# Expert chunks of 256 columns, cut from a stream of whole batches

## The diff under test

A chunk now takes 256 columns of the stream of its expert, in which batches lie one behind the other at a pitch of 64 (experts 0 and 3) or 43 columns (experts 1 and 2). A batch may straddle two chunks; both then copy it and add it, each the part that it holds. Two short chunks replace the four: one of 4 batches of expert 1 (172 columns), one of 2 batches of expert 0, 1 of expert 3 and 1 of expert 2 (128 + 64 + 43 columns). In the second, each of the three parts has matmuls and activations of its own. The expert, list positions and offsets of each chunk are worked out on 64 partitions and brought into the table by a DMA. A chunk has 11 copies on GpSimd (3 + 4 of 43 columns and 4 of 21) and 11 adds on VectorE (4 of 64 columns and 7 of 43); those that a chunk doesn't need read or write spare columns.

```diff
-BS = 3 * SEG
+BS = NT
-SLOTS = 11
-RC = SLOTS * SEG
-KEPT = (3, 2, 2, 3)
-LEAD = (9, 4, 4, 9)
+WIDE, NARROW = NT, NT - HEAD
+PITCH = (WIDE, NARROW, NARROW, WIDE)
+LEADS = (((1, 4),), ((0, 2), (3, 1), (2, 1)))
+NLEAD = len(LEADS)
+NWIDE, NNARROW = CH // WIDE, (CH + 2 * NARROW - 2) // NARROW
...
+            for n in range(NB + 1):
+                chunks = -(-max(0, PITCH[e] * (n - AHEAD[e])) // CH)
...
+NRMIN, NR = chunk_counts()
...
 def hidden(...)
-                        out = ps1[j][:, k * size:(k + 1) * size]
+                        for x, at, width in parts or ((e, 0, size),):
+                            out = ps1[j][:, k * size + at:k * size + at + width]
...
-                hidden(r + R0, e, lambda xp, db: xs[:, parity, 2 * xp + db, 0:RC], RC)
+                hidden(r + R0, e, lambda xp, db, at, width: xcols[:, parity, 2 * xp + db, at:at + width])
...
+            sp.wait_ge(chunks_known, 1)
+            sp.dma_start(tab[0:1, 0:NR * ROW].rearrange("o (r k) -> o r k", k=ROW), rowi[0:NR, :]).then_inc(chunks_in, 16)
...
+            def add_slots(r, parity):
+                dve.load(at_regs, tab[0:1, bass.ds(r * ROW + 2, 3)])
...
+                dve.load(wide_regs, atab[0:1, bass.ds(wides, NWIDE)])
+                dve.load(narrow_regs, atab[0:1, bass.ds(narrows, NNARROW)])
+                dve.wait_ge(y_taken, r + (NLEAD + NS1 + 1))
+                dve.wait_ge(y_free, r + NLEAD)
+                for j, address in enumerate(wide_regs):
...
+                    i = one_add(address, y, wides + j, WIDE)
+                i.then_inc(wide_added, 1)
+                dve.wait_ge(wide_added, r + 1)
...
+                for j, address in enumerate(narrow_regs):
+                    y = moved(window, place + (j * NARROW + YM - XM))
+                    i = one_add(address, y, narrows + j, NARROW)
+                i.then_inc(y_free, 1)
...
 def stage_columns(r, parity)
+                for j in range(NWIDE, NNARROW):
+                    nc.gpsimd.tensor_copy(moved(front, places[j]), X[:, :, bass.ds(cols[j], NARROW)])
+                for j in range(NWIDE):
+                    i = nc.gpsimd.tensor_copy(moved(back, places[j] + beside),
+                                              X[:, :, bass.ds(cols[j] + NARROW, HEAD)])
+                i.then_inc(x_half_staged, 1)
+                pool.wait_ge(x_half_staged, r + 1)
+                for j in range(NWIDE):
+                    i = nc.gpsimd.tensor_copy(moved(front, places[j]), X[:, :, bass.ds(cols[j], NARROW)])
+                i.then_inc(x_staged, 1)
```

More of the change, by code:

```diff
@@ L45, with chunk_counts, lead_parts @@
 SEG = NT - 2 * HEAD
-BS = 3 * SEG
+BS = NT
 CB = CH // NT
-SLOTS = 11
-RC = SLOTS * SEG
-KEPT = (3, 2, 2, 3)
-KEPT0 = (0, 0, 1, 0)
-LEAD = (9, 4, 4, 9)
[L53 to L61, removed]
+WIDE, NARROW = NT, NT - HEAD
+PITCH = (WIDE, NARROW, NARROW, WIDE)
+SKIP = (0, 0, HEAD, 0)
+LEADS = (((1, 4),), ((0, 2), (3, 1), (2, 1)))
+NLEAD = len(LEADS)
+AHEAD = tuple(sum(n for part in LEADS for x, n in part if x == e) for e in range(E))
+NWIDE, NNARROW = CH // WIDE, (CH + 2 * NARROW - 2) // NARROW
+NONE_AT = NWIDE
+REGION = -(-(NB + NNARROW) // (4 * 2)) * 8
+LIST_AT = tuple(NONE_AT + REGION * e for e in range(E))
+NLIST = NONE_AT + REGION * E
+NONE_NARROW = LIST_AT[1] + NB
+ROW = 5 + NNARROW
+NCNT = NB * WIDE // CH
+SPARE = max(NWIDE * WIDE, NNARROW * NARROW)
+COLS = TOK + SPARE
+XLAST = (NB - 1) * NT + HEAD
+XC = XLAST + WIDE + 1
+XM, YM = NARROW + 1, NARROW
+XP, YP = CH + NARROW + 3, CH + NARROW + 2
+XA = 2 * DB * XP + XM
+def chunk_counts():
+    low, high = {0: 0}, {0: 0}
+    for e in range(E):
+        least, most = {}, {}
+        for taken in low:
+            for n in range(NB + 1):
+                chunks = -(-max(0, PITCH[e] * (n - AHEAD[e])) // CH)
+                least[taken + n] = min(least.get(taken + n, TOK), low[taken] + chunks)
+                most[taken + n] = max(most.get(taken + n, 0), high[taken] + chunks)
+        low, high = least, most
+    return low[2 * NB], high[2 * NB]
+NRMIN, NR = chunk_counts()
+def lead_parts(n):
+    parts, at = [], 0
+    for e, batches in LEADS[n]:
+        parts.append((e, at, PITCH[e] * batches))
+        at += PITCH[e] * batches
+    return parts, at
 WE = 8192
@@ L186, in program, with moved @@
         zeros = hbuf[:, 0, 0, 0:2, :].rearrange("p h c -> p (h c)")
+        def moved(view, column):
+            return bass.AP(view.tensor, column + view.offset, view.ap)
         def w1(e, part, db, hb):
@@ L1076, in _, with gelus @@
             act.wait_ge(first_in, 2 * 16)
-            def gelus(g, e, size=CH, js=range(4)):
+            def gelus(g, e, size=CH, js=range(4), parts=None):
                 first = isinstance(g, int) and g == 0
@@ L1173, in bias, with lead_bias @@
                 for db in range(DB):
[L1174 to L1177, removed]
+                    for x, at, width in parts or ((e, 0, size),):
+                        i = nc.scalar.activation(
+                            ycols[:, bass.ds(parity, 1), db, at:at + width].rearrange("p o c -> p (o c)"),
+                            psy2[:, bass.ds(parity, 1), db * size + at:db * size + at + width]
+                            .rearrange("p o c -> p (o c)"),
+                            ACT.Identity, bias=b2[:, bass.ds(x * DB + db, 1)], scale=1.0 / WS)
                 i.then_inc(y_taken, 1)
+            def lead_bias(n):
+                parts, size = lead_parts(n)
+                bias(n, None, n % 2, size, parts)
             act.wait_ge(slots_ready, 1)
-            for e in range(E):
-                gelus(NS1 + e, e, LEAD[e] * SEG)
-                if e == 0:
+            for n in range(NLEAD):
+                parts, size = lead_parts(n)
+                gelus(NS1 + n, None, size, parts=parts)
+                if n == 0:
                     store(NS1 - 1, 1)
                 else:
-                    bias(e - 1, e - 1, (e - 1) % 2, LEAD[e - 1] * SEG)
+                    lead_bias(n - 1)
             def step(r, parity):
@@ L1205, in _, with hidden @@
         def _(pe):
-            def hidden(g, e, rhs, size=CH):
+            def hidden(g, e, rhs, size=CH, parts=None):
                 first = isinstance(g, int) and g == 0
@@ L1215, in hidden @@
                         hb = 2 * j + k
-                        out = ps1[j][:, k * size:(k + 1) * size]
[L1217 to L1224, removed]
+                        for x, at, width in parts or ((e, 0, size),):
+                            out = ps1[j][:, k * size + at:k * size + at + width]
+                            n = 0
+                            for wp, xp in ((0, 0), (0, 1), (1, 0)):
+                                if first and k == 0 and (wp == 1 or xp == 1):
+                                    pe.wait_ge(w_split, j + 2 if wp == 1 else 1)
+                                for db in range(DB):
+                                    mm = pe.matmul(out, w1(x, wp, db, hb), rhs(xp, db, at, width),
+                                                   start=(n == 0), stop=(n == 5))
+                                    n += 1
                     mm.then_inc(l1_done, 1)
@@ L1246, in output @@
                         between()
[L1247 to L1255, removed]
+                    for x, at, width in parts or ((e, 0, size),):
+                        out = (psy2[:, bass.ds(parity, 1), db * size + at:db * size + at + width]
+                               .rearrange("p o c -> p (o c)"))
+                        n = 0
+                        for hb in range(HB):
+                            if isinstance(g, int) and g == 0 and db == 0 and hb == HB // 2:
+                                pe.wait_ge(w_split, 8)
+                            for wp, hp in ((0, 0), (0, 1), (1, 0)):
+                                h = hbuf[:, bass.ds(parity, 1), hp, hb, at:at + width].rearrange("p o c -> p (o c)")
+                                mm = pe.matmul(out, w2(x, wp, hb, db), h, start=(n == 0), stop=(n == 3 * HB - 1))
+                                n += 1
                 mm.then_inc(y_done, 1)
@@ L1322, in _, with lead, output_lead @@
             pe.wait_ge(r_split, 4 * E)
[L1324 to L1330, removed]
+            def lead(n):
+                parts, size = lead_parts(n)
+                pe.wait_ge(x_staged, n + 1)
+                hidden(NS1 + n, None, lambda xp, db, at, width: xcols[:, n % 2, 2 * xp + db, at:at + width],
+                       size, parts)
+            def output_lead(n):
+                parts, size = lead_parts(n)
+                output(NS1 + n, None, n % 2, size, parts=parts)
             lead(0)
             output(NS1 - 1, SH, 1)
-            for e in range(1, E):
-                lead(e)
-                output_lead(e - 1)
+            for n in range(1, NLEAD):
+                lead(n)
+                output_lead(n - 1)
             def place():
@@ L1359, in step @@
                 if r == 0:
-                    output_lead(E - 1)
```

(140 more changed lines are left out.)

232 lines of the change are left out of this document (99 added, 133 removed).

## What the kernel has to compute

```python
head, wrist, proprio = context_c[:, :21], context_c[:, 21:42], context_c[:, 42:]
gate_scores = softmax(gate_logits)                 # one row of 4 scores per batch
topk_w, topk_i = jax.lax.top_k(gate_scores, 2)     # each batch goes to 2 of 4 experts
topk_w = topk_w / (topk_w.sum(axis=-1, keepdims=True) + 1e-08)
w_be = ...                                         # (batch, expert), zero where not picked
mask = ones(4, 64); mask[1, 21:42] = 0; mask[2, :21] = 0
for e in range(4):
    h = gelu(context_c @ ew1[e] + eb1[e])          # 256 -> 1024
    y = h @ ew2[e] + eb2[e]                        # 1024 -> 256
    out = out + w_be[:, e][:, None, None] * mask[e][None, :, None] * y
shared = gelu(context_c @ sw1 + sb1) @ sw2 + sb2
return out + shared
```

## Where the time went without the edit

| | |
|---|---|
| median of 3 runs | 546.58 us |
| span of the profiled execution | 545.4 us |
| TensorE matmul busy | 537.1 us (98%) |
| VectorE busy | 396.7 us (73%) |
| ScalarE busy | 264.4 us (48%) |
| GpSimd busy | 169.1 us (31%) |
| share of L1222 and L1254 in the chain that ended last | 42% and 42% |

### One profiled run, no edit

One profiled execution on the slowest core, in us unless ns is written; L12 is line 12 of the kernel. 1 busy time (PEld: TensorE's weight loads), 2 busy tenths in 40 slices (PEclk: granted clock), 3 DMA queues, 4 the chain that ended last, 5 costly groups with the idle time before them and its releaser, 6 DMA issues.

```text
span 545.4 us, 16500 instructions
## 1 busy us (share of the span) xinstructions
PE 537.1 (98%) x5070; PEld 479.9 (88%) x5071; DVE 396.7 (73%) x1047; ACT 264.4 (48%) x662; POOL 169.1 (31%) x527
## 2 busy tenths in 40 slices
PE   8999999999999999999999999999999999999995
PEld 5888888886899999999999999999999999875775
DVE  4989998675965757777676585787885755577686
ACT  5765757652444444344343442443443433569570
POOL 0180000000074523534435244333243230095600
PEclk9999999999999999999999999999999999999999
DMA  8731344300100001323311001000000000094234
GB/s 263 236 150 47 108 138 148 119 2 1 40 2 3 2 3 69 123 84 117 118 41 41 1 3 22 2 3 2 2 4 2 3 4 4 4 340 155 87 106 135
DMA packets 29290, 37.27 MB, mean 68 GB/s; under 512 B 5321, under 2 KB 24801, under 8 KB 28946
## 3 DMA queue, kind: packets, MB, share of 16 engines
q1 hardware_dynamic: 29106, 35.97, 19.9%
q0 software_dynamic: 96, 0.20, 0.1%
HBM read 27.69 MB, written 8.53 MB: 66 GB/s over the span
## 4 chain that ended last, share of the span: by engine, by line
PE 95%; DMA 1%; DVE 1%; issue 1%; SPq 1%; POOL 0%; ACTq 0%; ACT 0%; DVEq 0%; POOLq 0%
PE ps_hidden L1222 42%; PE ps_out L1254 42%; PE ps_hidden L628 4%; PE ps_hidden L671 2%; DMA W<-in_xT 1%; PE ps_turn L654 1%; PE ps_small L654 1%; PE ps_out L641 1%; PE ps_out L1303 1%; PE ps_hidden L654 0%; SPq L1034 0%; PE ps_out L693 0%; PE ps_hidden L710 0%; PE ps_hidden L687 0%; DVE hbuf L1448 0%
## 5 line engine op out<-in xcount | busy, mean ns | idle before, releaser
L1254 PE MATMUL ps_out<-hbuf,W 128*128 128x242 f16 (+4 forms) x2304 | 242.9, 266 | 0.0
L1254 PEld LDWEIGHTS ps_out<-hbuf,W 128*128 (+1 forms) x2304 | 218.3, 98 | 17.0 <-DVE W L1433 0.3
L1880 POOL COPY xs<-X 128x88 f16 x334 | 117.0, 399 | 273.0 <-PE ps_hidden L1222 158.9
L1087 ACT ACTIVATE h<-ps_hidden,b 128x242 f32<-128x242 f32 (+3 forms) x384 | 151.9, 462 | 63.9 <-PE ps_hidden L1222 59.6
L1222 PE MATMUL ps_hidden<-xs,W 128*128 128x242 f16 (+2 forms) x1536 | 156.1, 262 | 0.2 <-issue 0.2
L1222 PEld LDWEIGHTS ps_hidden<-xs,W 128*128 (+1 forms) x1536 | 143.5, 98 | 8.0 <-issue 0.5
L1450 DVE TENSOR_TENSOR hbuf<-h,hbuf 128x484 f16<-128x484 f32 (+4 forms) x192 | 126.4, 658 | 7.5
L1743 DVE SCALAR_TENSOR_TENSOR acc<-ytmp,wrow,acc 128x44 f32 (+1 forms) x334 | 62.8, 260 | 81.6 <-ACT ytmp L1174 72.7
L1448 DVE CAST hbuf<-h 128x484 f16<-128x484 f32 (+4 forms) x192 | 84.1, 438 | 10.3 <-ACT h L1087 9.5
L1222 PE MATMUL ps_hidden<-X,W 128*128 128x256 f16 (+1 forms) x768 | 87.6, 273 | 1.1 <-DVE X L1431 0.5
L1174 ACT ACTIVATE ytmp<-ps_out,b 128x242 f32<-128x242 f32 (+3 forms) x64 | 25.5, 450 | 125.8 <-PE ps_out L1254 125.8
(11 more groups left out here) (307 smaller groups left out, 277.8 us busy)
## 6 DMA issues: line engine op xcount, KB each, us to landing
stage<-in_ew SPq DMA_DIRECT2D x16, 512.0 KB, 3.9
stage<-in_xR SPq DMA_DIRECT2D x8, 512.0 KB, 3.8
moved_rows<-stage SPq DMA_DIRECT2D x8, 512.0 KB, 2.6
X<-moved_rows SPq DMA_DIRECT2D x8, 512.0 KB, 9.4
out_rows<-X SPq DMA_DIRECT2D x16, 256.0 KB, 2.2
W<-in_xT SPq DMA_DIRECT2D x7, 512.0 KB, 10.1
W<-in_fw SPq DMA_DIRECT2D x1, 2304.0 KB, 11.0
W<-in_sw SPq DMA_DIRECT2D x4, 256.0 KB, 3.7
```

The lines of the kernel that those rows point to most:

```text
L1087: i = nc.scalar.activation(h32[:, j, k * size:(k + 1) * size], ps1[j][:, k * size:(k + 1) * size], ACT.Gelu_apprx_tanh, bias=b1[:, bass.ds ...
L1254: mm = pe.matmul(out, w2(e, wp, hb, db), h, start=(n == 0), stop=(n == 3 * HB - 1))
L1880: i = nc.gpsimd.tensor_copy(xs[:, parity, :, j * SEG:(j + 1) * SEG], X[:, :, bass.ds(cols[j], SEG)])
```

## Expected

TensorE's matmuls were taken as the bound: 301.6 us of expert and short chunks before, 272.5 + 18.5 = 291.0 us after with 26 chunks, 10.6 us less, giving 536 us, range 525.5 to 547.5 us.

## Measured

Change in run time: +3.9%.

The changed kernel takes 568.13 us (567.91 to 568.73, 4 runs) against 546.63 us for the kernel before on the same chip; the ratio is 1.039, 95% interval 1.038 to 1.0405. The profiled execution has a span of 567.0 us, against 545.4 us before.

What follows compares the result with a forecast made beforehand.

Steps and rivals of the forecast that it cites:

- The number of chunks: Expert chunks on TensorE: 26 or 27, 25 possible, against 28 before; 26 save 10.6 us, 25 save 21, 27 cancel the gain.
- The rate of TensorE: Matmuls of the expert chunks: a piece of 256 columns takes 5.24 us, so a chunk 10.48 us.
- The short chunks: Short chunks on TensorE: near 18.5 us after the change, against 23.8 us before.
- The staging on GpSimd: Copies on GpSimd: still 11 per chunk but wider, held by its 158.9 us wait for TensorE, 5.7 us a chunk.
- The longer table arithmetic and its DMA: Work before the first short chunk: costs at most about 1 us.
- VectorE waited 72.7 us ahead of its adds, which should hold the wider adds: Adds on VectorE: the 72.7 us of waiting ahead of them should hold the wider adds.
- Why the adds grew: Adds on VectorE: the prediction spoke of them only as wider and gave their growth no size.
- The strongest way to the other side: Expert chunks: remainders of four experts fall badly, 28 chunks needed, 10.4 us more, about 557 us; chance of slower overall 0.18.

## Afterwards

### Why the prediction was wrong

Forecast were 536 us, 10.6 us less; measured were 568.1 us, 21.5 us more. The main cause: in every chunk VectorE loads the addresses of its adds into registers in three loads, the last two at addresses that the first brings, and no work runs on it for 2.7 us meanwhile. Its step grew to 10.25 us, 11.4 us where the step also adds a constant, against TensorE's 10.48 us a chunk, and TensorE waited. With these loads taken out of the chunks and every add kept, all at the places of one list, the kernel took 536.2 us.

- **The number of chunks** was said to decide, and 26 was called likeliest. There are 26. This held, by an estimate of the padding that could as well have given 27.
- **The rate of TensorE**, 5.24 us for 48 matmuls of 256 columns, held: the changed kernel has such pieces wherever it isn't kept waiting, and the kernel without the loads ran 25 chunks in 263.1 us, against 25 x 10.48 = 262.0. The Trainium skill, in "TensorE: Matmul & The Clock Gate", section "Wait — 56ns, not 53.3ns?", gives a matmul in a row, once the clock is at its upper level, as its columns at 2.4 GHz and about 2.5 ns; for 256 columns that is 109.2 ns by estimate, and the trace agrees with 5.24 / 48 = 109.2 ns.
- **The short chunks** were put at 18.5 us; their four pieces took 3.57 + 5.33 + 3.56 + 5.32 = 17.8 us. Held.
- **The staging on GpSimd** was said to fit. It did: GpSimd waited 170.6 us for TensorE.
- **The longer table arithmetic and its DMA** were put at no more than about 1 us before the first short chunk. No cost shows: that chunk starts at 155.6 us, and at 157.5 us before the change. Why it starts earlier was not tried.
- **"VectorE waited 72.7 us ahead of its adds, which should hold the wider adds"** is the step that failed. It asked whether the adds fit, and left the register loads out of the sum. The kernel before loads eleven registers in one load, which runs inside the very wait that was counted as room (72.7 us, 2.6 us for each of 28 chunks). Its trace has that load (L1748) and a chunk's last split and first adds:

```profile
L1748 DVEq TENSOR_LOAD <-tab x28: 1281/1292/1310, 198.4 to 470.4; - x28
...
279.12 0.66 DVE L1450 TENSOR_TENSOR hbuf<-h,hbuf 128x484 f16<-128x484 f32 x1
282.34 2.19 DVE L1743 SCALAR_TENSOR_TENSOR acc<-ytmp,wrow,acc 128x44 f32 x11 [2.55 <-ACT ytmp L1174]
```

The load, 1.29 us, starts at 279.1 us with the split and ends 0.65 us behind it; the idle 2.55 us are put down to `ytmp`, which came last. Counted as a step, before: 4.3 us of splits, 2.0 us of adds, and about 1.0 us for the load with what stands around it (the gap that the changed kernel has with a single load of eleven) is 7.3 us of 9.92. That leaves 2.6 us, and a constant fits (1.2 us, added to the data of the second mixture in eight chunks). After: 4.3 us of splits, 2.7 of loads, 3.3 of adds and handshake, 10.25 us of 10.48. That leaves 0.2 us for 1.2 us of constant in eight chunks, and for the index work of the second mixture that follows. The growth of about 3 us is 1.7 us of loads and 1.2 us of adds; the adds alone would have fitted, since with all of them and one load of eleven in each chunk the kernel took 539.8 us.
- **Why the adds grew** was taken to be their width. It isn't, for the narrow ones: seven adds of 43 columns take 1.86 us, and with every add cut to 22 columns and all loads kept seven take 1.81 us, about 0.26 us each (that kernel took 558.6 us), where the kernel before made eleven of 22 in 2.02 us, 0.18 us each. In the chain of waits each is preceded by register instructions in the queue (0.07 us and gaps); that these set the pace is not shown.
- **The strongest way to the other side** was said to be a bad number of chunks. It was the loads.

Where the time went then: of the 24.3 us lost in the chunks, 16.5 us are idle TensorE (269.5 us busy in a window of 286.0 us). The rest is in the matmuls, 269.5 us busy where the same ones without the loads are busy for 262.8 us. After TensorE had idled for 3.56 us its mean granted clock over the next 3 us was 0.52, near the lower of its levels, 1.2 GHz, and the next 48 matmuls took 6.75 us where others take 5.40 us (from the first issue to the last end); over the whole stretch the clock was 0.98, and 1.00 without the loads. The late shared chunks took 31.5 us against 22.1: VectorE's mark that all sums are in came 2.1 us after TensorE had ended its last output there (495.5 and 493.4 us), and 5.2 us before that end in the kernel before (476.5 and 481.6 us). The second mixture took 65.1 us against 62.5, with a granted clock of 0.50 in its first 3 us, behind 3.16 us of idle TensorE. Without the loads these were 24.7 and 62.6 us, so 2.6 us of the late stretch are not the loads' doing; TensorE then still waits there for ScalarE's `h` (1.55 us) and for VectorE (1.01 us). So a lateness of one engine was paid three times: as a wait, as a slower clock after the longer waits, and at the end, where the second mixture waits for the last sums.

The Trainium skill, in "DMA: Bandwidth & Descriptors", section "Latency and other measured facts", gives `tensor_load` a floor of about 600 ns. The traces here differ, and the measurement decides: with three loads at places known beforehand, the one of four registers took 0.34 us (0.336 to 0.353 us in 26 chunks), and in the changed kernel the load of the chunk count, a single register, took 0.32 us. Other loads took longer: the ones of three and seven registers 0.75 and 1.04 us, and the single load of eleven registers 1.29 us.

### What to carry to other kernels

For each engine add up one step, with its register loads, semaphore turns and idle "issue" time, and compare that sum with the step of the engine that sets the pace; busy time leaves just those parts out, and a wait ahead of an instruction is not all room, since loads may already run in it. Of the ways tried here to bring eleven addresses from a table, one load from a place known beforehand was the cheapest: a row and two lists at addresses that the row brings cost 1.7 us more a chunk, 0.9 us for the number of loads and 0.8 us for the chain. And look in the trace whether the instructions of an edit are there: of a set of three loads put ahead of a second set, two loads whose registers are overwritten before they are used were missing. When the room is used up, look also at the steps that carry extra work, for they overrun first.

### What the runs showed of the hardware

- Register loads on VectorE held up the work behind them in both places tried: moved ahead of the splits they left about the same gap (2.90 us, and 2.70 where they were) and the same time, 568.1 us.
- A register load ran beside the work just ahead of it: in the kernel before, a load of eleven registers started at 279.1 us, as the last split did, took 1.29 us and ended 0.65 us behind the split.
- From the last split to the first add it is 1.03 us with eleven registers in one load, 1.93 us with 3 + 4 + 7 in three independent loads, 2.70 us with three chained ones, and 3.75 us with the load of three made twice.
- Two loads, of four and seven registers, took 0.34 and 1.04 us from fixed places, and 2.0 us together from places that a load before them brought.
- In the group of seven, an add took about 0.26 us whether it had 22 or 43 columns in each of two blocks (1.81 and 1.86 us for seven).
